# Attention: the place of the layer-norm shift in VectorE's program

**Profiler page.** One profiled execution on the slowest core, in us unless ns is written; L12 is line 12 of the kernel. 1 busy time (PEld: TensorE's weight loads), 2 busy tenths in 40 slices (PEclk: granted clock), 3 DMA queues, 4 the chain that ended last, 5 costly groups with the idle time before them and its releaser, 6 DMA issues. The chain is left out here.

```text
span 1702.1 us, 35471 instructions; the slowest of 8 cores (1683.4 to 1702.1 us)
## 1 busy us (share of the span) xinstructions
PE 1506.7 (89%) x12978; PEld 1022.3 (60%) x12978; DVE 1264.4 (74%) x2603; ACT 1042.0 (61%) x1547; POOL 456.7 (27%) x617
## 2 busy tenths in 40 slices
PE   5749999898999999999968989958888884988898
PEld 2327777676777777777755545526666663555555
DVE  6776676576777677767658979888888884678777
ACT  3534555454555555555546669838888883767776
POOL 1000222122122222222238701014545553021110
PEclk9989999999999999999989989969999995899999
DMA  8899999999999999999920000000000000111112
GB/s 247 219 226 235 222 229 242 198 236 223 236 225 235 229 238 227 231 234 245 217 43 1 1 1 1 1 1 2 2 3 3 2 3 1 47 41 50 40 54 58
DMA packets 150349, 210.66 MB, mean 124 GB/s; under 512 B 64420, under 2 KB 113192, under 8 KB 150050
## 3 DMA queue, kind: packets, MB, share of 16 engines
q1 hardware_dynamic: 121196, 113.70, 29.2%
q10 hardware_dynamic: 28982, 94.69, 23.8%
HBM read 178.03 MB, written 3.80 MB: 107 GB/s over the span
## 5 line engine op out<-in xcount | busy, mean ns | idle before, releaser
L514 PE MATMUL p_large<-tile_x,p_matrices 128*128 128x240 f16 (+5 forms) x1440 | 424.6, 295 | 2.8 <-DMA tile_x<-p_pix_x 2.8
L516 PE MATMUL p_large<-tile_x,p_matrices 128*128 128x240 f16 (+5 forms) x1440 | 424.6, 295 | 0.0
L515 PE MATMUL p_large<-tile_x,p_matrices 128*128 128x240 f16 (+5 forms) x1440 | 424.5, 295 | 0.0
L487 POOL TENSOR_TENSOR x<-x,p_small_part 128x336 f32<-128x336 f32 x47 | 43.0, 914 | 565.9 <-ACT p_small_part L642 554.7
L588 ACT ACTIVATE p_matrices<-taps 128x1920 f16<-128x1920 f16 x96 | 172.3, 1795 | 36.6 <-issue 36.5
L514 PEld LDWEIGHTS p_large<-tile_x,p_matrices 128*128 128x128 f16 x1440 | 144.8, 101 | 50.8 <-issue 2.9
L516 PEld LDWEIGHTS p_large<-tile_x,p_matrices 128*128 128x128 f16 x1440 | 140.9, 98 | 48.3
L515 PEld LDWEIGHTS p_large<-tile_x,p_matrices 128*128 128x128 f16 x1440 | 140.9, 98 | 47.9
L686 DVE BATCH_NORM_STATS2 p_part<-p_y 128x6 f32<-128x448 f32 x96 | 60.2, 627 | 124.1 <-PE p_means L566 80.7
L1790 POOL TENSOR_TENSOR a_p_lo<-a_p_f,a_p_hi 128x384 f16<-128x384 f32 x128 | 114.3, 913 | 131.0 <-ACT a_p_f L1641 130.3
L514 PE MATMUL p_small<-p_pix_x,small_taps 128*128 128x336 f16 (+2 forms) x480 | 126.9, 280 | 24.0 <-DVE p_pix_x L666 12.5
(11 more groups left out here) (357 smaller groups left out, 4016.3 us busy)
## 6 DMA issues: line engine op xcount, KB each, us to landing
taps<-lines ACTq DMA_DIRECT2D x186, 480.0 KB, 8.8
x_c<-in_x_pix SPq DMA_DIRECT2D x48, 448.0 KB, 8.7
small_taps<-small_lines SPq DMA_DIRECT2D x48, 416.0 KB, 6.9
tile_x<-p_pix_x SPq DMA_DIRECT2D x285, 56.0 KB
p_x_in<-in_x_pix SPq DMA_DIRECT2D x40, 392.0 KB
m_gates<-gates SPq DMA_DIRECT2D x16, 588.0 KB, 4.8
x<-in_x_rev SPq DMA_DIRECT2D x12, 672.0 KB, 10.6
p_y_rows<-p_y SPq DMA_DIRECT2D x285, 21.0 KB
```

Of the source, the lines that this page charges most:

```text
L514: pe.matmul(out, t_hi, hi, start=first, stop=False)
L515: pe.matmul(out, t_hi, lo, start=False, stop=False)
L516: return pe.matmul(out, t_lo, hi, start=False, stop=last)
```

**Timings so far.**

| what | value |
|---|---|
| time, median of 3 runs | 1706.05 us (1703.59 to 1731.93) |
| the profiled execution: its time | 1703.81 us |
| its span on the slowest core (core 2) | 1702.1 us |
| spans of all cores | 1683.4 to 1702.1 us |
| attention, from 1117 to 1372 us on core 2 | 255.0 us |
| busy in that stretch: PE, DVE, ACT, POOL | 213.78, 220.90, 204.98, 120.33 us |
| mean granted TensorE clock in that stretch | 0.94 |

**Reference program.**

```python
def _ln_c(v, eps=1e-06):
    m = jnp.mean(v, axis=1, keepdims=True)
    s = jnp.var(v, axis=1, keepdims=True)
    return (v - m) / jnp.sqrt(s + eps)
...
x = x + _L0_conv_ref(_ln_c(x), ...)                 # 31x31 and 5x5 depthwise convolutions
t = t + _L0_ffn_ref(_ln_t(t), ...)                  # feed-forward, quantized
x = x + _L1_conv_ref(_ln_c(x), qkv_w, qkv_b, proj_w, proj_b, bias_table, rel_index)
...
qkv = (xw @ qkv_w + qkv_b)                          # 7x7 windows, 12 heads of 8 channels
attn = jax.nn.softmax(q @ k.T * scale + bias, axis=-1)
out = (attn @ v) @ proj_w + proj_b
...
t = t + _L1_ffn_ref(_ln_t(t), ...)                  # four experts, top two
```

**Modification.** The stage that makes `shift` is taken from its place ahead of the queries in VectorE's list and put behind the last queries and the first keys of the same step. All stages run as often as before, with the same operands and the same waits.

```diff
             pipelined(dve, ROUNDS, RINGP, [
                 (invert, DIVIDE), (divide, DIVIDE), (largest, SCORE), (only(0, rest), 4), (lessen, SCORE),
-                (only(1, statistics), 0), (only(1, fold), 0), (only(2, shifts), 0), (only(1, queries(0, bank_b)), 4), (only(0, join), PROJECT),
+                (only(1, statistics), 0), (only(1, fold), 0), (only(1, queries(0, bank_b)), 4), (only(0, join), PROJECT),
                 (only(3, keys(1, bank_b)), 4), (only(1, queries(1, bank_c)), 4),
-                (only(2, queries(2, bank_b)), 4), (only(2, keys(0, bank_c)), 4),
+                (only(2, queries(2, bank_b)), 4), (only(2, keys(0, bank_c)), 4), (only(2, shifts), 0),
                 (only(3, keys(2, bank_c)), 4), (only(0, rest_of_values), 8), (feed, 0),
             ])
```

**After the run.** New time over old: 0.9929, so faster.

| what | before | with the change |
|---|---|---|
| median of 21 runs each | 1715.23 us | 1699.83 us |
| fastest | 1696.95 us | 1691.92 us |
| ratio, 95% interval | | 0.9929 (0.9900 to 0.9958) |
| profiled execution, slowest core | 1702.1 us span | 1693.1 us span |
| mean span of the eight cores | 1692.1 us | 1683.0 us |

The kernel became faster by 0.7%, with an interval of 0.4 to 1.0%. The medians and the fastest are over all 21 runs; in some of them the cores of one die show a lower granted clock and take longer (up to 1855.41 us), and the ratio is taken without these. Ahead of the first norm the cores took 1109.4 us on average before and 1111.0 us after: the gain lies in the attention stage. The length of a strip is the distance between two starts of the shift (L1697) in a core's timeline; it is "steady" from the fifth strip on.

The account below looks back on a forecast made before the run. It took VectorE, busiest in attention (220.90 of 255 us), as on the path ahead of the division. Over 14 strips 3.2 to 11.4 us, taken as 5: 1706 - 5 = 1701 us, 8 in 10 between 1694 and 1707.

Parts of the forecast that it names:

- The mechanism: Attention stage: VectorE's 11.4 us idle for rstd, 14 times, gets covered; freed time reaches TensorE through the division it awaits.
- the last term of the sum: Attention strips: 0.23 to 0.43 us where the wait is short, up to 0.8 elsewhere; 3.2 to 11.4 us, 5 taken.
- ScalarE takes part back: Attention strips: ScalarE, with only 0.23 us to give at its next TensorE wait, and GpSimd's work reduce the gain.
- The way to the other side: Norm: ScalarE waits some 0.5 us for the shift in 16 strips, delaying low keys and copies; costs 8 us, gives 1714.

**Why the gain was twice the forecast.**

**The mechanism was right, as far as it went.** The prediction said that VectorE, busiest in the attention stage, waits idle for GpSimd's rstd ahead of the shift; that queries and keys put ahead of the shift cover that wait; and that the freed time reaches TensorE through the division. With the shift moved behind the queries and keys the wait for rstd fell from 11.4 to 0.9 us, and TensorE's for the division from 16.0 to 5.3 us. The main cause of the gain is that VectorE no longer stands idle for 0.83 us in each steady strip, and nothing else about the order: with the shift left at its old place but made from a constant, so that nothing was to be waited for, the strip took 16.57 us, as with the change (16.56), against 17.16 before. With 0.76 us of other work put on VectorE ahead of the division, and queries and keys still early, 0.42 of the 0.60 us a strip were lost (16.98 us) and the gain in time was gone (ratio 1.002); part of that loss lay in the first four strips, which became 2.2 to 3.0 us longer.

**The size was half.** The forecast was 5 us; the ratio 0.9929 of 1706 us is 12 us (7 to 17 by its interval), and the attention stage, from the first norm to the last, shrank by some 9.8 us on six cores (254.6 before) and by about 7 on two, which agree with it. Applied to 1706 us the ratio gives 1693.9 us, at the lower edge of the range of 1694 to 1707 us. That the measured median of 1699.83 us lies so close to the forecast of 1701 is luck: its counterpart for the kernel before is 1715.23 us, not the 1706 us that the forecast started from. The step that was too small is the last term of the sum: of a possible 3.2 to 11.4 us, 5 were taken, because ScalarE was said to have only 0.23 us to give. Two things were mis-sized there.

- The terms were read from an early strip, where VectorE waited 0.43 us for rstd and ScalarE 0.23 us for its low keys' matmul. In the steady strips, from the fifth of the 16 on, those were 0.83 and 0.40 us; the total that the prediction itself named, 11.4 us in 14 times, was already 0.81 us each. The steady strips shrank from 17.16 to 16.56 us, 0.60 us each, 6.6 us over eleven strips, and the first four together gave 0.2 to 0.4 us. That ScalarE takes part back was right in kind: once VectorE was freed, ScalarE set the pace. An activation of 0.43 us more per strip on ScalarE cost nothing before the change (17.16 us) and 0.33 us with it (16.89 us). An estimate from these rows: VectorE alone would have come to 17.16 - 0.83 = 16.33 us, and ScalarE held the strip at 16.56. ScalarE also gave more than its 0.40 us of idle time: from the start of the norm to the start of the low keys it took 1.78 us before and 1.25 us with the shift moved, 0.53 us less, as the low keys now start 1.25 us after a norm that takes 1.39 us. The waits are not paid quite one to one: with the shift between the queries and the keys 0.59 us of the wait went (0.24 us were left) and the strip became 0.48 us shorter, 16.68 us.
- The clock was not in the sum at all. Around TensorE's idle time of 1.2 to 1.4 us, on six of eight cores, the granted clock fell twice to 0.50 (1.2 GHz), for some 3 us, and each fall made a strip 1.3 to 1.6 us longer. With the wait cut to 0.38 us there were none. The two falls are 2.9 us of the 9.8. With matmuls put into the idle time of the kernel before, and the strip as long as before, the falls went too, and the stage took 252.4 to 253.1 us instead of 254.6.

**The way to the other side did not come.** It was feared that ScalarE, running earlier, would reach the norm before the later shift, at 0.5 us in each of 16 strips. In the steady strip the shift was done 0.76 us before the norm began. ScalarE waited for a shift 3 times, 11.0 us, against once, 9.2 us, before: 1.8 us more in two waits, both among the first strips.

**What stays open.** Which strip the clock falls in is not settled by the length of the gap alone. With the shift between queries and keys TensorE's gap, its idle time for the division, was 0.76 to 0.90 us, shorter than before, and there were three long strips per core instead of two; with the extra VectorE work it was 1.05 to 1.30 us with one; and cores with the same steady gap of 1.23 us had two or none in one run of one kernel. What the runs show is a count: in the four kernels with a gap of 0.3 to 0.65 us (the shift moved, the shift made from a constant, the shift moved with ScalarE work added, the gap filled with matmuls) none of 32 cores had a long strip from the fourth on, and in the four with 0.75 us or more (before, before with ScalarE work, the shift between queries and keys, VectorE work ahead of the division) 26 of 32 had. The gap alone was changed, with the strip as long as before, only in the kernel with the matmuls; where the gap was closed, the strip became shorter too.

**What to carry to other kernels.**

In an in-order program an instruction that waits for a slow side engine belongs behind the work that is ready, as far back as its own reader allows; what that pays is the idle time in the steady part, up to what the engine that takes over the pace can give. So read both from a steady repetition and not from the first ones, and expect the gain to stop at the second engine: here 0.60 of 0.83 us, of which ScalarE's idle time, 0.40 us, foretold only a part. A TensorE wait in a busy loop may cost more than its length, since the clock can fall in it or just behind it; look at the granted clock around the few repetitions that are longer than the rest.

**What the runs showed of the hardware.**

- TensorE's clock fell from 1.00 to 0.50 within an idle time of 1.37 us, 0.6 us before its end, with the engine otherwise busy (5.91 of 6 us a little later), and was back after about 3 us. Elsewhere it fell up to 0.8 us behind the end of such a wait, with TensorE at work again. One fall made a strip 1.3 to 1.7 us longer.
- A shorter gap did not mean fewer falls: 0.76 to 0.90 us gave three long strips per core, 1.23 us two or none. So a change that shortens a wait only in part may get back less than it frees: 0.48 us less per strip on the steady strips (16.68 against 17.16 us), but only 3.7 us on the stage (254.6 to 250.9), since a third long strip came.
- Five more matmuls of 128 x 294 in each strip, in the idle time, made the stage shorter by some 2 us (252.4 to 253.1 against 254.6), although the first four strips became longer.
